# Where GpSimd's power stands in a round of the first layer's attention and routing

## The diff under test

In each round GpSimd's power stands last, behind the gathers of the round (and the constants in round 1) and behind the second half of the round's scatters. Before, it stood behind the first half of the scatters and ahead of all else. Nothing is added or dropped.

```diff
             for n in range(0, N + 8):
                 if 0 <= n - 8:
                     scatter(n - 8, range(0, QUAD // 2))
-                if n < N + 3:
-                    deviations(n)
                 for m in more.get(n, ()):
                     fetch(m)
                 if n == 1:
                     constants()
                 if 0 <= n - 8:
                     scatter(n - 8, range(QUAD // 2, QUAD))
+                if n < N + 3:
+                    deviations(n)
```

## What the kernel has to compute

```python
h = _L0_tok_ref(x, L0_tok_w)                                  # take(w, x): a gather of 8192 rows
h = h + _L0_attn_ref(_layernorm(h, axis=-1), ...)             # attention inside blocks of 128 tokens
h = h + _L0_ffn_ref(_layernorm(h, axis=-1), ...)              # each token to 2 of 4 groups, experts by weights
...
def _layernorm(x, axis=-1, eps=1e-05):
    m = jnp.mean(x, axis=axis, keepdims=True)
    v = jnp.var(x, axis=axis, keepdims=True)
    return (x - m) / jnp.sqrt(v + eps)
```

## Baseline

| what | value |
|---|---|
| time, median of 3 (lowest, highest) | 1930.64 us (1929.28, 1932.09) |
| the profiled execution, time and span | 1932.48 us, 1930.8 us |
| GpSimd busy over the whole span | 956.2 us (50%) |
| PE busy over the whole span | 1644.1 us (85%) |
| POOL `rstds` L560 (the power) | 20 times, median 1662 ns, from 13.0 to 233.6 us |
| POOL scatters L571 | 128 times, mean 998 ns, 127.7 us |
| GpSimd busy between 93 and 148 us | 43.85 us of 55 |
| GpSimd busy between 234 and 300 us | 48.54 us of 66 |
| PE busy between 234 and 300 us | 7.88 us of 66 |
| VectorE idle until a power, all told | 16.9 us, 7 times |

### Its profile

How to read it: one execution, slowest core, us unless ns; L and a number is a source line. 1 busy time by engine, 2 the same in 40 slices (tenths; PEclk the granted TensorE clock), 3 DMA queues, 4 the chain that set the end, 5 groups by cost and what they waited for, 6 DMA issues and landing times. The chain is left out here.

```text
span 1930.8 us, 44942 instructions
## 1 busy us (share of the span) xinstructions
PE 1644.1 (85%) x13854; PEld 1424.1 (74%) x13854; DVE 1054.9 (55%) x3384; ACT 912.1 (47%) x1864; POOL 956.2 (50%) x988
## 2 busy tenths in 40 slices
PE   5888608999999999999999697999766549999990
PEld 3555408999999999999999464666655438888880
DVE  2576774555555555555553593888578812222214
ACT  4666504444454444444443385666544324444440
POOL 7887773333333455333335552334177745555551
PEclk9989758999999999999999798999866569999995
DMA  3333212221122222212211384333411017666648
GB/s 102 110 116 105 73 60 58 60 58 52 52 52 58 62 67 66 53 53 63 52 41 35 111 292 177 100 104 103 121 51 39 16 44 199 179 167 164 175 125 269
DMA packets 202679, 187.27 MB, mean 97 GB/s; under 512 B 26839, under 2 KB 169189, under 8 KB 200530
## 3 DMA queue, kind: packets, MB, share of 16 engines
q1 hardware_dynamic: 163728, 129.48, 24.0%
q0 software_dynamic: 30128, 46.52, 8.3%
q10 hardware_dynamic: 8594, 8.40, 1.3%
HBM read 114.39 MB, written 78.99 MB: 100 GB/s over the span
## 5 line engine op out<-in xcount | busy, mean ns | idle before, releaser
L1274 POOL DMA_INDIRECT YT<-e_y_t,e_place x131 | 132.7, 1013 | 383.7 <-DVE e_y_t L1444 383.7
L1346 PE MATMUL ps<-w,e_g_t 128*128 (+1 forms) x2256 | 300.3, 276 | 0.0
L1375 ACT ACTIVATE e_gate_t<-ps 128x512 f32<-128x512 f32 x282 | 168.4, 597 | 273.2 <-PE ps L1315 272.4
L1315 PE MATMUL ps<-e_xT,e_w1s 128*128 128x128 f32 x2096 | 278.1, 276 | 0.4 <-ACT e_xT L1382 0.4
L1322 PE MATMUL ps<-e_xT,e_w3s 128*128 128x128 f32 x2096 | 277.7, 276 | 0.0
L1346 PEld LDWEIGHTS ps<-w,e_g_t 128*128 128x128 f32 x2256 | 274.2, 192 | 2.7 <-issue 1.2
L1315 PEld LDWEIGHTS ps<-e_xT,e_w1s 128*128 128x128 f32 x2096 | 256.3, 193 | 0.7 <-ACT e_xT L1382 0.7
L1322 PEld LDWEIGHTS ps<-e_xT,e_w3s 128*128 128x128 f32 x2096 | 256.0, 193 | 0.0
L2422 POOL DMA_INDIRECT YT<-i_y_t,i_place x160 | 155.4, 971 | 168.8 <-DVE i_y_t L2480 81.5
L1430 DVE TENSOR_TENSOR e_g_t<-e_gate_t,ps 128x512 f32<-128x512 f32 x282 | 193.6, 687 | 45.5 <-PE ps L1322 40.8
L2446 ACT ACTIVATE i_h_t<-ps,i_b_t 128x320 f32<-128x320 f32 x256 | 131.8, 527 | 180.3 <-PE ps L2512 178.9
(11 more groups left out here) (313 smaller groups left out, 2826.5 us busy)
## 6 DMA issues: line engine op xcount, KB each, us to landing
i_w<-in_L_ffn_W SPq DMA_DIRECT2D x64, 512.0 KB, 5.1
f_bd<-BD SPq DMA_DIRECT2D x128, 128.0 KB, 2.7
BD<-d_pos SPq DMA_DIRECT2D x15, 1024.0 KB, 4.9
w<-in_L_ffn_W SPq DMA_DIRECT2D x48, 256.0 KB
XS<-filler SPq DMA_DIRECT2D x32, 325.0 KB
i_x<-XS SPq DMA_DIRECT2D x64, 130.0 KB
YT<-filler SPq DMA_DIRECT2D x32, 256.0 KB
d_got<-YT SPq DMA_DIRECT2D x16, 512.0 KB, 5.9
```

Source lines behind the costliest of these rows:

```text
L1274: nc.gpsimd.indirect_dma_start(out=YT0, out_offset=bass.IndirectOffsetOnAxis(ap=place[:, n % RING:n % RING + 1], axis=0), in_=y[:, n % RIN ...
L1315: last = nc.tensor.matmul(p1[p][:, bass.ts(c, P)], of, xT[:, n % 2, :], start=True, stop=True)
L1346: last = nc.tensor.matmul(py[v % 3][:, 0:D], g[:, p, c, :], w2[:, e, c, :].rearrange("p o d -> p (o d)"), start=(c == 0), stop=(c == CH - 1))
L1375: nc.scalar.activation(gate[:, p], p1[p][:], ACT.Silu).then_inc(s["e_gate"], 1)
```

## Forecast, written ahead of the run

GpSimd's in-order queue was taken to set the pace; 5 to 6 us lost early, up to 1 at power 9, less 1.5, gave plus 5 us, passed to the end: 1935.6 us, range 1931.5 to 1940.

## Measured

| what | before | after |
|---|---|---|
| time, median (lowest to highest, 8 runs each) | 1931.5 us (1929.28 to 1932.3) | 1938.49 us (1936.01 to 1940.41) |
| the profiled execution, time and span | 1932.48 us, 1930.8 us | 1939.15 us, 1937.5 us |
| last scatter starts | 290.46 us | 296.43 us |
| TensorE's first work for the experts | 297.08 us | 303.01 us |
| VectorE idle until a power | 16.9 us, 7 times | 40.1 us, 10 times |

A forecast was written before the change was run, and what follows sets the result against it.

The forecast's parts named there:

- The loss is a phase, paid once, in the early rounds.: GpSimd's queue: the list between two powers stays as long as before, so only a phase is lost, once, early.
- Power 3 near 50 us, 5 us of it reaching ScalarE, perhaps 6 after power 4.: Rounds 3 and 4: gathers start power 3 about 8 us later; ScalarE's slack of 3 leaves about 5, perhaps 6.
- Round 2's shifts come only some 3 us later and add nothing on top.: VectorE, round 2: shifts it had waited 4.6 us for come some 3 us later, at no further cost.
- The cause that the prediction named: Round 3: eight gathers ahead of power 3 delay it about 8 us, of which about 5 us reach ScalarE.
- The sum: End of the stage: 5 to 6 us lost early, up to 1 more at power 9, less 1.5: plus 5 us.
- Up to 1 more where power 9 stands behind eight scatters.: Scatter rounds, GpSimd's power 9: standing behind eight scatters adds up to 1 us to the loss.
- Less 1.5: Sixth pair's first scatter: GpSimd stands idle when the weights come, which returns up to 1.5 us.
- The other side, 1929 us: Slack in rounds 3 to 5 takes nearly all the delay, earlier scatters save 1.5 us or more; faster 0.06.

## Afterwards

### Why the prediction was right, and where it was not

Some words first. In round n of the pipeline GpSimd raises variances to a power ("power n"). From its result VectorE forms the shifts, and with the result and the shifts ScalarE makes the normalised `rows` for the experts, the stage behind the last scatter. A quad is four tiles of 128 tokens.

The kernel became slower because GpSimd's power moved behind its round's gathers in the rounds ahead of the scatters. Each power still comes one list after the last, but the whole sequence comes later by the gathers put in front, and VectorE and ScalarE wait for it in order. There are two ways for the wait to reach ScalarE, and each costs nearly the whole by itself. With only the powers of rounds 0 and 1 moved the experts started 5.0 us later (1938.24 us against 1930.35), with only those of rounds 3 to 7 moved 6.5 us later (1939.13 us), with only those from round 8 on moved no later than in the trace of before (1932.73 us, 0.4 to 4.1 us above before by its interval). The whole change: 5.9 us at the start of the experts, 7.0 us in the medians (5.4 to 8.9). The figures at the experts come from one traced execution each, and two traces of the same instructions (before, and the kernel with only the powers from round 8 on moved, up to round 7) stood up to 2.3 us apart; so they carry the mechanism, and the medians the size.

- **"The loss is a phase, paid once, in the early rounds."** Right. Powers 3 and 4 stood 11.7 us apart before and after, both 8.0 us later; the `rows` were 5.3 us late in round 4, VectorE's shifts 6.9 us in round 10, and the last scatter 6.0 us. The delay didn't pile up round by round, and it didn't go away. That the engines meet only at such waits is also what the Trainium skill says in "Trainium Architecture — The Big Picture", section "Inside one NeuronCore": each engine has its own instruction stream and they "synchronize only through semaphores"; the traces agree, as VectorE worked on to its shifts of round 1 and only there stood idle, 6.96 us, for GpSimd's power.
- **Power 3 near 50 us, 5 us of it reaching ScalarE, perhaps 6 after power 4.** The numbers came out: power 3 at 49.69 us, ScalarE's `rows` 5.26 us late in round 4 and 5.81 us in round 5 (57.52 to 63.33 us, the latter behind a wait of 0.43 us for the shifts).
- **"Round 2's shifts come only some 3 us later and add nothing on top."** This is the step that failed. The 3 us are right (36.68 to 39.70 us), but the prediction passed over round 1. Power 1, behind round 0's eight gathers before and after, now stands behind round 1's four and the constants too; its shifts came at 33.65 instead of 28.17 us, VectorE's maxima and denominators of the first quad stood behind them, and ScalarE's exponentials waited 3.79 us. ScalarE was as late as predicted before power 3 could delay it: with only rounds 0 and 1 changed its `rows` started at 51.66 us, as in the whole change (51.74 us). The cause that the prediction named was sufficient too (53.47 us with rounds 3 to 7 alone), and the two overlap instead of adding. The sum held by luck: it counted one of two ways that cost nearly the same, and the one passed over was hidden behind it.
- **"Up to 1 more where power 9 stands behind eight scatters."** Half a microsecond of it came, and from power 8. Round 9's shifts came 9.28 us late after a wait of 2.26 us for the power, and round 10's only 6.93 us late: that wait was absorbed. Power 8 stands behind all eight scatters of its round too, and its shifts came 7.16 us late, where round 7's had come 6.64 us late. Another 0.9 us arose in round 7 (shifts 5.78 us late in round 6, 6.64 us in round 7), where TensorE's queries ran at a lower clock. That need not be a cost of the change: the last section shows the same low clock in the same place without it. With only the powers from round 8 on moved, the median rose by 2.4 us.
- **"Less 1.5", from taking the sixth pair's first scatter at once.** Mis-sized: 0.7 us. Before, the scatter started 1.60 us behind the end of the weights (227.10 to 228.70 us). After, GpSimd stood ready and idle and still started 0.91 us behind them (233.54 to 234.45 us).
- **The sum.** "5 to 6", "up to 1" and "less 1.5" make 3.5 to 5.5 us; the "plus 5" taken from them stands near their upper end, and the 7.0 us between the medians are above all of it.
- **The other side, 1929 us**, needed slack in rounds 3 to 5 for nearly all of 8 us. In round 4 it was about 3 us (power 3 over at 43.3 us, `rows` at 46.48 us before the change), and in round 1 the maxima had none: before the change too VectorE sat idle 3.04 us until the power, and they started right behind the shifts, at 28.25 us.

The range, 1931.5 to 1940 us, holds the 1938.49 us measured. The middle, 1935.6 us, was 2.9 us low: 0.9 us at the stage's end (5.93 against 5), 0.8 us behind it in the profiled executions, 0.9 us in the time of before itself, whose median went from 1930.64 us with 3 runs to 1931.5 us with 8, and 0.3 us that isn't placed. The first two of these come from one trace each side, so the split is rough; it's no more than single executions differ.

### What to carry to other kernels

When a short instruction that others wait for is moved behind a long list in an in-order queue, don't weigh the list alone: the same list lies between two such instructions either way, and the cost is the phase at the first rounds, read at the first wait where the consumer has no slack. Look for every instruction that stands behind the waiting one in the consumer's queue, also where it needs nothing of the producer. Two waits that end at the same time hide each other: only moving one part at a time shows that each would cost nearly the whole, and that mending one gives next to nothing back. Before a microsecond or two between two traces is put down to a change, look for a second trace of the same code: here two of them stood 1.9 us apart when they reached round 8.

### What the runs showed of the hardware

The same matmuls behind the same idle time can run at either clock, with or without the change. In round 7 TensorE's first two matmuls after an idle stretch took 0.9 us longer than before the change. Windows of 2 us, columns: us, then busy us of PE, PEld, DVE, ACT and POOL with counts, granted clock, DMA share, GB/s. Before, then after:

```profile
84.00:86.00 2.00, 0.02 (x1) 0.00 (x0) 1.97 (x12) 1.90 (x5) 1.70 (x2) 1.00 0.93 291
86.00:88.00 2.00, 1.73 (x3) 0.82 (x4) 1.90 (x11) 0.73 (x2) 1.39 (x3) 0.80 0.14 35
88.00:90.00 2.00, 2.00 (x7) 1.38 (x6) 1.60 (x8) 1.56 (x9) 1.98 (x2) 0.50 0.24 66
```

```profile
90.00:92.00 2.00, 0.00 (x0) 0.00 (x0) 1.97 (x12) 1.96 (x5) 1.10 (x2) 0.59 0.75 238
92.00:94.00 2.00, 1.99 (x3) 0.95 (x4) 1.86 (x11) 0.00 (x0) 0.78 (x1) 0.50 0.12 33
```

TensorE's timeline for the queries, before and after:

```profile
86.27 1.18 PE L1045 MATMUL ps<-xT,wq 128*128 128x512 f32 x2 [2.25 <-ACT xT L670]
```

```profile
92.01 2.08 PE L1045 MATMUL ps<-xT,wq 128*128 128x512 f32 x2 [2.22 <-ACT xT L670]
```

The same place in the kernel with only the powers from round 8 on moved, which up to here has the instructions of the kernel before:

```profile
84.00:86.00 2.00, 1.57 (x2) 0.84 (x3) 1.90 (x13) 0.38 (x1) 1.39 (x3) 0.57 0.61 185
```

```profile
84.43 2.08 PE L1048 MATMUL ps<-xT,wq 128*128 128x512 f32 x2 [2.21 <-ACT xT L673]
```

The idle time ahead is the same, 2.2 us, but in the trace of before the clock was still at its full level (2.4 GHz) when the queries began and fell to the half (1.2 GHz) while TensorE worked on; after it had fallen during the idle time, and the queries ran wholly at 1.2 GHz: 2.08 instead of 1.18 us. The difference is the size of the 0.9 us of round 7. In the third trace, without the change up to that point, the queries took 2.08 us as well, and in round 5 it was the trace of before that had the slower ones (1.89 against 1.13 us). So the difference is one between executions; no run ties it to the change. The Trainium skill, "TensorE: Matmul & The Clock Gate", Part 1, names two clock states, 1.2 and 2.4 GHz, set by how busy the engine has been; the traces agree with the two levels, 0.50 and 1.00.

The second point is the lag of a released scatter: with GpSimd idle and waiting, 0.91 us passed between the end of VectorE's weights and the scatter's start, in the changed kernel and in the one with only the rounds from 8 on changed (227.31 to 228.22 us). The kernel before shows 0.89 us at the one such place that it has (202.12 to 203.01 us).
